# Cross attention and a quantised feed-forward block: another order for the first score tile, the merge matrix and the query turns

**Profile.** How to read it: one execution, slowest core, us unless ns; L and a number is a source line. 1 busy time by engine, 2 the same in 40 slices (tenths; PEclk the granted TensorE clock), 3 DMA queues, 4 the chain that set the end, 5 groups by cost and what they waited for, 6 DMA issues and landing times. The chain is left out here.

```text
span 531.4 us, 7420 instructions
## 1 busy us (share of the span) xinstructions
PE 522.8 (98%) x2478; PEld 345.4 (65%) x2478; DVE 437.5 (82%) x819; ACT 301.9 (57%) x455; POOL 151.4 (28%) x101
## 2 busy tenths in 40 slices
PE   6999999999999999999999999999999999999997
PEld 5888788888888888888888444444444445444444
DVE  5788999979699698896669688778878787699985
ACT  4795866657647565575333754554654533977620
POOL 3369556556357553673131000000000000000000
PEclk9999999999999999999999999999999999999999
DMA  8918689775876957942576639658301101879785
GB/s 283 307 56 140 200 201 155 236 172 188 200 113 218 196 171 190 153 161 80 114 80 186 237 68 309 229 189 254 109 10 40 40 0 26 331 260 394 274 284 195
DMA packets 77745, 93.61 MB, mean 176 GB/s; under 512 B 36113, under 2 KB 54801, under 8 KB 75153
## 3 DMA queue, kind: packets, MB, share of 16 engines
q1 hardware_dynamic: 77712, 93.21, 63.8%
HBM read 59.77 MB, written 25.43 MB: 160 GB/s over the span
## 5 line engine op out<-in xcount | busy, mean ns | idle before, releaser
L1433 PE MATMUL gu<-hid,gu_T 128*128 128x512 f16 x496 | 111.1, 379 | 0.0
L1433 PEld LDWEIGHTS gu<-hid,gu_T 128*128 128x128 f16 x496 | 48.5, 98 | 58.5
L1204 ACT ACTIVATE hid<-gu,gu_mul 128x512 f32<-128x512 f32 x63 | 43.2, 685 | 54.1 <-PE gu L1433 47.1
L1300 DVE SCALAR_TENSOR_TENSOR hid<-gu,gu_mul,hid 128x512 f32 (+1 forms) x63 | 47.0, 748 | 28.6 <-PE gu L1433 16.9
L1316 DVE TENSOR_REDUCE hmax<-hid 128x1 f32 (+2 forms) x48 | 52.7, 1110 | 1.3 <-DVE hid L1300 1.3
L904 PE MATMUL mm<-cT_hi,qT_hi 128*128 128x512 f32 x128 | 50.6, 395 | 1.6 <-DVE cT_lo L577 1.6
L1242 ACT ACTIVATE h<-hid,inv 128x512 int8<-128x512 f32 (+3 forms) x35 | 44.3, 1343 | 11.7 <-DVE gu_T L1353 11.7
L906 PE MATMUL mm<-cT_hi,qT_lo 128*128 128x512 f32 x128 | 49.9, 390 | 0.0
L905 PE MATMUL mm<-cT_lo,qT_hi 128*128 128x512 f32 x128 | 49.8, 389 | 0.0
L452 ACT ACTIVATE probs<-probs,nmax 128x512 f32<-128x512 f32 x32 | 23.1, 722 | 46.4 <-DVE nmax L634 46.3
L904 PE MATMUL mm<-wm_hi,p_hi 128*128 128x512 f32 x120 | 49.3, 411 | 0.0
(11 more groups left out here) (185 smaller groups left out, 1045.3 us busy)
## 6 DMA issues: line engine op xcount, KB each, us to landing
h_dram<-hid SPq DMA_DIRECT2D x3, 2816.0 KB, 9.3
hid<-h_dram SPq DMA_DIRECT2D x3, 2816.0 KB, 12.3
cb<-in_ctx_dram SPq DMA_DIRECT2D x28, 256.0 KB, 7.9
cx<-in_ctx_dram SPq DMA_DIRECT2D x7, 1024.0 KB, 10.4
x<-in_x_dram SPq DMA_DIRECT2D x5, 1024.0 KB, 6.0
x_dram<-x SPq DMA_DIRECT2D x20, 256.0 KB, 2.5
xq<-x_dram SPq DMA_DIRECT2D x5, 1024.0 KB, 10.7
x<-x_dram SPq DMA_DIRECT2D x5, 1024.0 KB, 4.9
```

Source lines behind the costliest of these rows:

```text
L1204: nc.scalar.activation(silu[SILU_AT[i]], gu[2 * (i % 3)][:], ACT.Silu, scale=gu_mul[:, 0, i:i + 1]).then_inc(silu_done, 1)
L1300: nc.vector.scalar_tensor_tensor(hid[:, b % SLOTS, i * L:(i + 1) * L], gu[2 * (i % 3) + 1][:], gu_mul[:, 1, i:i + 1], silu[SILU_AT[i]], AL ...
L1433: last = nc.tensor.matmul(gu[2 * (i % 3) + g][:], gu_T[:, g, h, i * P:(i + 1) * P], xT[p][:, h, :], start=h == 0, stop=h == T - 1)
```

**Timings so far.**

| | before |
|---|---|
| median of 3 runs | 534.43 us (533.23 to 534.64) |
| profiled execution | 533.2 us, span 531.4 us |
| TensorE matmul busy | 522.8 us (98%) |
| VectorE busy | 437.5 us (82%) |
| ScalarE busy | 301.9 us (57%) |
| GpSimd busy | 151.4 us (28%) |
| granted TensorE clock | 1.0 |
| DMA moved | 93.61 MB, 176 GB/s |

**Reference program.**

```python
q = layernorm(x)
s = where(mask, -1e9, q @ ctx.T / sqrt(512))
att = softmax(s) @ ctx                      # 512 x 512
x = x + swapaxes(att) @ W_merge.T + b_merge # the merge matrix works along the rows of att
h = layernorm(x), fake-quantised with one scale over the whole tensor
h = silu(h @ Wg.T) * (h @ Wu.T), fake-quantised with one scale over the whole tensor
x = x + h @ Wd.T                            # weights fake-quantised by row, 1408 hidden columns
```

**Patch.** The first score tile is made in three passes: the four high by high matmuls, the four that take the query's low part, then the four that take the context's low part, with the second query turn between the last two passes and ten filler matmuls after them. The loads, turns and low parts at the start are put in another order to match, and the fillers ahead of the first tile go from 12 to 10. The merge matrix's turns come behind the second and third score tile (two each) instead of the first, second and third. From step 2 on, the four query turns of the next batch stand together behind the second mixed tile instead of one ahead of each; step 1 is as it was.

```diff
--- before.py
+++ after.py
@@ -172,7 +172,13 @@
 
                 Q1_AFTER = ((), (), (0, 1), (2, 3))
 
-                FIRST_TURNS = (0, 1, 2, T, 3, T + 1, T + 2, T + 3)
+                def turned_ahead(n, k):
+
+                    if n == B - 1:
+                        return ()
+                    return (k,) if n == 1 else range(T) if k == T // 2 else ()
+
+                FIRST_TURNS = (0, 1, T, 2, 3, T + 1, T + 2, T + 3)
 
                 def turns(n, g):
 
@@ -301,10 +307,8 @@
 
                     sp.dma_start(xs[0][:, 0, :], x_t[0][:, 0, :]).then_inc(x0_in[0], 16)
                     for t in range(T):
-                        if t == T - 1:
-                            sp.dma_start(xs[0][:, 1, :], x_t[0][:, 1, :]).then_inc(x0_in[1], 16)
                         sp.dma_start(cx[:, t, :], ctx_t[0][:, t, :]).then_inc(c0_in[t], 16)
-                    for t in range(2, T):
+                    for t in range(1, T):
                         sp.dma_start(xs[0][:, t, :], x_t[0][:, t, :]).then_inc(x0_in[t], 16)
                     load_mask(0)
                     sp.dma_start(xs[2][:], w_merge.rearrange("(t p) l -> p t l", p=P)).then_inc(wm_in, 16)
@@ -516,15 +520,17 @@
                     for n in range(B):
                         last, start = n == B - 1, n == 0
                         for t in range(T):
+                            if start and t == 2:
+                                merge_hi(2)
                             exps(n, t)
                             if start:
-                                if t in (0, 2):
-                                    merge_hi(t + t // 2)
+                                if t in (1, 2):
+                                    merge_hi(2 * t - 1)
                                 if t < 2:
                                     transposed_hi(0, T + 2 + t)
                                 probs_hi(n, t)
-                                if t < 2:
-                                    merge_hi(t + 1)
+                                if t == 0:
+                                    merge_hi(0)
                             elif t:
                                 probs_hi(n, t - 1)
                         if not start:
@@ -551,8 +557,8 @@
                                     norm1(n + 1, k)
                             context_hi(n)
                             for k in range(T):
-                                if not last:
-                                    transposed_hi(n + 1, T + k)
+                                for g in turned_ahead(n, k):
+                                    transposed_hi(n + 1, T + g)
                                 mixed_hi(n, k)
                                 if not last:
                                     make_mneg(n + 1, k)
@@ -747,15 +753,15 @@
                     nc.vector.tensor_scalar(qn[:, 0, :], xs[0][:, 0, :], rstd1[:, 0:1], nmr1[:, 0:1],
                                             ALU.mult, ALU.add).then_inc(q_ready, 1)
                     transposed_lo(0, 0)
+                    transposed_lo(0, 1)
                     first_stats(1)
-                    transposed_lo(0, 1)
+                    transposed_lo(0, T)
+                    first_bias(1)
                     transposed_lo(0, 2)
-                    first_bias(1)
-                    transposed_lo(0, T)
                     transposed_lo(0, 3)
                     first_stats(2)
+                    transposed_lo(0, T + 1)
                     first_bias(2)
-                    transposed_lo(0, T + 1)
                     for n in range(B):
                         last, start = n == B - 1, n == 0
                         if not start:
@@ -766,14 +772,14 @@
                                 probs_lo(n, t - 1)
                             mask_and_max(n, t)
                             if start:
-                                if t == 0:
-                                    merge_lo(0)
-                                elif t < T - 1:
+                                if 0 < t < T - 1:
                                     probs_lo(n, t - 1)
-                                    merge_lo(t)
-                                else:
+                                    merge_lo(2 * t - 2)
+                                elif t == T - 1:
                                     row_stats1(1, 0, 1)
                                 invert_sum(n, t)
+                                if t == 1:
+                                    merge_lo(1)
                                 if t == T - 1:
                                     row_stats1(1, 1, 2)
                                 if t < 2:
@@ -817,8 +823,8 @@
                             weights_max(n)
                             weights_step(n)
                             for k in range(T):
-                                if not last:
-                                    transposed_lo(n + 1, T + k)
+                                for g in turned_ahead(n, k):
+                                    transposed_lo(n + 1, T + g)
                                 mixed_lo(n, k)
                             if n == 1:
                                 clip_factors()
@@ -928,6 +934,26 @@
                         product(mm[k], qT_hi, qT_lo, cT_hi, cT_lo, k, s_done,
                                 turn=T + k + 1 if n == 0 and k < T - 1 else None)
 
+                    def first_scores():
+
+                        rows = slice(0, P)
+
+                        def one_pass(a, b, first, final):
+                            for t in range(T):
+                                last = nc.tensor.matmul(mm[0][:], a[:, t, rows], b[:, t, :], start=first and t == 0,
+                                                        stop=final and t == T - 1)
+                            return last
+
+                        pe.wait_ge(t_hi, turns(0, T - 1))
+                        one_pass(qT_hi, cT_hi, True, False)
+                        pe.wait_ge(t_lo, turns(0, T))
+                        one_pass(qT_lo, cT_hi, False, False)
+                        transposes(0, T + 1)
+                        pe.wait_ge(t_lo, turns(0, T - 1))
+                        one_pass(qT_hi, cT_lo, False, True).then_inc(s_done, 1)
+                        for _ in range(10):
+                            nc.tensor.matmul(tr[1][:, 0:P], ident16[:], ident16[:], start=True, stop=True)
+
                     def merged(m, k):
                         if k == 0:
                             pe.wait_ge(c_ready, m + 1)
@@ -956,14 +982,17 @@
                         nc.tensor.matmul(tr[3][:, 0:P], ident16[:], ident16[:], start=True, stop=True)
                     for g in FIRST_TURNS[:T + 1]:
                         transposes(0, g)
-                    for _ in range(12):
+                    for _ in range(10):
                         nc.tensor.matmul(mm[0][:, 0:P], ident16[:], ident16[:], start=True, stop=True)
                     for n in range(B):
                         last, start = n == B - 1, n == 0
                         for k in range(T):
-                            scores(n, k)
+                            if start and k == 0:
+                                first_scores()
+                            else:
+                                scores(n, k)
                             if start:
-                                for g in ((0, 1), (2,), (3,), ())[k]:
+                                for g in ((), (0, 1), (2, 3), ())[k]:
                                     merge_transpose(g)
                         for k in range(T):
                             if not start:
@@ -980,8 +1009,8 @@
                                 for g in Q1_AFTER[k]:
                                     transposes(n + 1, T + g)
                             else:
-                                if not last:
-                                    transposes(n + 1, T + k)
+                                for g in turned_ahead(n, k):
+                                    transposes(n + 1, T + g)
                                 mixed(n, k)
                     for k in range(T - 1):
                         merged(B - 1, k)
```

**Outcome.** The kernel needs nearly the same time, 0.4% less.

| | before | changed |
|---|---|---|
| median of 10 runs | 534.34 us (533.23 to 540.4) | 532.27 us (531.24 to 533.33) |
| ratio to before | | 0.996 (95% interval 0.9941 to 0.9979) |
| profiled execution | 533.2 us, span 531.4 us | 531.56 us, span 529.7 us |
| TensorE matmul busy | 522.8 us | 522.5 us |
| VectorE busy | 437.5 us | 436.1 us |

The change is worth 2.07 us in the medians and 1.64 us between the two profiled executions.

The account below looks back on a forecast made before the run. TensorE was taken to bound the attention part. From 534.4 us the start took 0.7 and the row of query turns about 0, giving 533.7, less a little for switches: 533.6 us, range 532.3 to 534.8.

Parts of the forecast that it names:

- the start: First score tiles: second tile at about 12.8 us instead of 14.59, 1.8 less 0.9 for later merge turns, net 0.7 us.
- the few tenths for tight low parts of the merge matrix: Ahead of the first mixed tile: tight low parts take a few tenths off the 0.9 us gain, leaving 0.7 us.
- any wait of TensorE on the copies of the four turns: Query turns in one row: no new wait expected; the slower case had the burst delay one tile per step by 0.3 us.
- A switch between turns and products: Query turns, five steps: a switch costs nothing by itself, so one switch instead of four gains about 0.
- what switches might cost after all: Query turns: allowance should switches cost something, a little off 533.7 us, giving 533.6.
- never idles through the first batch: Attention part: behind its first wait TensorE has no idle time in the first batch; only its work and waits near the start count.

**Why the prediction missed.**

**The main cause.** The change made the kernel 2.07 us faster in the medians (534.34 to 532.27), in three parts. Putting the four query turns of a step in one row gives 0.7: TensorE then goes from turns back to products once a step instead of four times, which takes a step's mixed tiles (the products with the merge matrix) and turns from 12.80 to 12.66 us, in five steps. Alone, this shortened TensorE's work from its first mixed tile to the feed-forward part from 267.78 to 267.05 us. The new start gives 0.65 between the two profiles up to the first mixed tile (24.72 to 24.07 us), and more in a typical execution: estimates from the medians put that tile at 25.9 us before and at 24.8 to 25.1 with the new start, 0.8 to 1.1 sooner. A shorter wait in step 0 gives 0.3.

**Right: the start, and what binds it.** The prediction said that the first tile would start 2 us sooner, that this was not the gain, and that the second tile would start at about 12.8 us, on VectorE's low part of query turn 1, with 0.9 us net less a few tenths: 0.7. Measured were 1.9 us, 13.05 us with that wait named in the trace, and 0.65 us at the first mixed tile. That the last figure fits so closely is in part luck: the second tile came 1.54 us sooner and not 1.8, less 0.89 for the merge matrix's transposes that now follow, and the few tenths for tight low parts of the merge matrix never came, nor did any wait of TensorE on the copies of the four turns. The passes are what brings the gain. With the first tile an ordinary product again and all else as changed, the kernel took 533.85 us, 1.6 more; the second query turn was made at 13.53 us instead of 10.53 and the second tile started at 15.54, by estimate about 1.3 us of it for want of the passes. With only the merge matrix's turns moved the kernel took 534.10 us against 534.21.

**Wrong, and the step that failed: "A switch between turns and products therefore costs nothing by itself, and five steps with one switch instead of four gain about 0."** The reasoning priced a set of four transposes (one turn) by the transposes and the one product behind them, found 0.44 us, compared it with 0.88 for eight, and stopped there. That part is right, but the cost of a switch sits further back, in products that the comparison left out. Of the nine behind the late first one, eight come up to 9 ns late each: a tile of twelve takes 2.86 us from its first product to the next turn (132.75 to 135.61) where an undisturbed one takes 2.72, and only 0.09 of that 0.14 is the late first product that the prediction had counted. The tiles beside it take 2.84, with five late products. Over a whole step a switch costs 0.05 us more than its transposes: three fewer save 0.14, and five steps 0.7. The forecast had 0.1 us for what switches might cost after all.

It is the switch on TensorE itself and not the copies that ScalarE and VectorE make of each turn: with those copies of a step in one row and the turns left in four places, the stretch stayed at 12.79 us. And it isn't a fixed price: with every turn in two halves, twice the switches, a step went from 12.80 to 12.88 us and not to 12.99; with six products between switches instead of twelve, fewer of them come late. Taking 10.88 us for the 48 products of a step without turns and 0.109 for each of the 16 transposes, the surplus is 0.17 us with four switches, 0.26 with eight and 0.03 with one.

**Missed: step 0.** The prediction held that TensorE "never idles through the first batch" behind its first wait, and took all behind the first mixed tile to shift as a block. But the profile of the kernel before has a wait in step 0: the weight load of the second query turn of batch 1 stands idle for 0.48 us until ScalarE has normalised that tile, and for 0.24 us in the changed kernel. VectorE begins the mask of the fourth score tile earlier against TensorE (at 24.27 us with the first mixed tile at 24.07, against 25.22 with 24.72), and ScalarE, whose work on that tile follows, is earlier by about as much (25.01 against 25.94). With only the merge matrix's turns moved the stretch from the first mixed tile to the feed-forward part was 0.31 us shorter as well, so this gain comes from moving them. Some 0.05 of the 0.3 us is a train of late products that the kernel before had at 24.72.

**Open.** Why the products behind a switch run late for so long isn't shown, nor was it tried to lengthen the run between switches. In three profiles of kernels with the old start TensorE also waited 0.6 to 1.4 us for the merge matrix's load, which the profile of the kernel before doesn't show. What that wait costs in a typical run isn't settled: moving the merge matrix alone gained nothing measurable.

**What to carry to other kernels.**

Price a change of work on a busy engine over a whole period, from one stage's first instruction to that of the next, and compare it with a period that lacks it; the two instructions at the seam hide a cost that is spread behind them. Where short matmuls interleave with a stream of long ones, try them in one run; here that was worth 0.14 us in some 34.5 us a step. A single profile's start can be luckier than the median's: compare the stretches that repeat, and judge the start by several executions.

**What the runs showed of the hardware.**

- A run of four 128-column transposes slows the 512-column float32 products behind it: 0.228 to 0.236 us apart instead of 0.227. Two patterns alternate from turn to turn, one with five of the next six products late (0.02 us in all), one with eight of the next nine (0.05 us), and the steps repeat them, with ScalarE's and VectorE's copies beside them or not.
- The kernel before has such a train at 24.72 us with no turn right ahead of it. There the weights were loaded late: the load begins 0.04 us behind the start of the product before it (24.53 against 24.49), where in the stream it begins with that product, and the last low part of the merge matrix, which the program has it wait for, was finished only at 24.48. The changed kernel, whose low part was ready at 23.61, has no train there. So a weight load that loses its lead may be what both share; that is a reading of two traces and wasn't tested.

```profile
23.79 0.69 DVE L583 TENSOR_TENSOR wm_lo<-zt,wm_hi 128x512 fp32r<-128x512 f32 x1
24.53 0.19 PEld L915 LDWEIGHTS mm<-wm_hi,p_hi 128*128 128x128 f32 x1
```

- One 128x128 transpose costs 0.109 us in a run although its record lasts 0.27. The Trainium skill, "TensorE: Matmul & The Clock Gate", Part 4: PE-mode transpose, gives about 275 ns for a bf16 one in a kernel; the trace agrees with it as the length of one (272 ns, float32) and not as what one adds to a stream.
- The same page, Back-to-back issue gap, says that in a stream the spacing is set by the weight load and the matmul together, and gives about 131 ns for 512 columns sustained and some 216 ns as the isolated gap. No stream here comes near the first: the float16 products of the last part stand 0.216 us apart (44 in 9.50 us), as the isolated gap has it, and the float32 ones 0.227 (48 in 10.88 us).
